# Two layers of attention and experts on one core: layer two's expert tiles processed in twos, and half of their down weights fetched from HBM

## The chip, the cores and the metric

One core of a Trainium2 chip runs the whole program. The metric is the device time in microseconds; lower is better. Engines are called by the profile's names: PE is TensorE (PEld its weight loads), DVE is VectorE, ACT is ScalarE, POOL is GpSimd, SP is SyncE, which here only issues DMAs.

## The reference

Two layers with residuals on 1024 tokens of 256 elements, all in fp32. With ln for the layer norm:

```
x = x + attn0(ln(x)) * silu(experts0(ln(x)))
x = x + attn1(ln(x)) * silu(experts1(ln(x)))
```

Layer one (n = 0 in the code) has 16-head causal attention and 16 experts with 256 hidden units. Layer two (n = 1) has a linear attention of its own and 32 experts with 96 hidden units, of which each token takes the best four, beside a shared one:

```
topw, topi = top_k(softmax(x @ router_w), 4);  topw /= sum(topw)
hmid = silu(x @ w_gate[e]) * (x @ w_up[e])          # per chosen expert e
routed = sum over e of topw[e] * (hmid @ w_down[e])
shared = silu(x @ ws_gate) * (x @ ws_up) @ ws_down
```

## The kernel before

The program is written engine by engine, and each engine runs its instructions in the order in which they are written; semaphores alone tie the engines together. The change lies in layer two's expert tiles, the stretch from 285 to 385 us.

Tokens are sorted by expert into 48 tiles of 128 rows. In layer two a tile is two parts of 64 rows, and each part has its own expert. All of a tile's matmuls with weights therefore come in pairs: one for rows 0 to 63 with the first part's expert, one for rows 64 to 127 with the second part's, side by side on 64 columns of the array each. The turns (transposes by a matmul with the identity) use the whole array. One tile takes these steps:

- POOL gathers the tile's rows by an indirect DMA from HBM into one of four slots (`gather`, L524).
- PE turns the tile (`turn`, L1034, two turns), and ACT copies it out of PSUM (`turn`, L699).
- PE does gate and up (`up`, L1052 for the first part, L1054 for the second). The first part's weights are read in place in `experts`, where all experts lie in SBUF. The second part's were copied by DVE into one of two slots (`copy_gate_up`, L1550).
- ACT does the SiLU (`gate`, L711), DVE multiplies (`gate`, L1539), PE turns the result (`turn_h`, L1065), DVE copies it out (`turned`, L1562).
- PE does the down product (`down`, L1087 and L1089); the second part's down weights were copied by DVE into `wo0_sb` (`copy_down`, L1556).
- ACT weighs the rows out of PSUM (`weigh`, L720), and SP stores them (`store`, L442).

`run_tiles` takes a list of (lag, every, work) for each engine and writes the program: at step u it places the work of tile u - lag for every entry, in the order of the list. A lag is thus a distance in tiles.

Beside the tiles run 8 rows' worth of layer two's attention: DVE adds three biases (`row_bias`, L1572), ACT applies the SiLU to v and u (`row_silu`, L750), and POOL makes the gains and shifts (`gate_row`, L565 and L567). POOL's part is not in `run_tiles`; it is written between the gathers:

```python
for t in range(4, s.NT):
    gather(t)               # waits for turn t - 4: xgT_done >= t - 3
    ...
    if s.n == 1 and t >= 8 and (t - 8) % 6 == 0:
        gate_row((t - 8) // 6)
...
def gate_row(i):
    ...
    po.wait_ge(s_e, i + 1)  # s_e is raised by row_silu(i) on ACT
    po.tensor_tensor(shift1[i // 4][:, i % 4, :], u1r[:, i, :], lnb_sb[:, :], ALU.mult)
    po.wait_ge(s_rows, 2 * i + 1)
    po.tensor_tensor(u1r[:, i, :], u1r[:, i, :], lng_sb, ALU.mult)
```

ACT's list has row_silu as (3, 6): its row i stands at step 6i + 3. After the tiles PE goes on with the shared expert (`shared_up`, L1249).

## Time and profile before

| what | us |
|---|---|
| median of 3 runs (lowest to highest) | 451.26 (450.57 to 452.19) |
| the profiled execution: its own time | 450.31 |
| its span | 448.5 |
| PE, DVE, ACT, POOL busy | 431.4, 339.2, 237.7, 228.2 |

The span is the time from the first to the last instruction of the profiled execution; the time is that of the whole execution and 1.8 us longer. Busy times overlap, since the engines run side by side. A matmul's end in the trace is modelled, so distances on PE are read from start to start. Every fp32 matmul with weights is two instructions, while a turn is one.

### The profile page before, as it was taken

To read this page: it belongs to the slowest core of one execution; us is meant where nothing else is said; L and a number is where in the kernel's file an instruction comes from. 1 tells how busy PE (TensorE), PEld (TensorE's weight loads), DVE (VectorE), ACT (ScalarE), POOL (GpSimd) and SP (SyncE) were. 2 spreads that over 40 slices of the span, in tenths; PEclk is the share of its full clock that TensorE was granted. 3 is DMA by queue.
4 is the path that set the end of the run, shared out by engine and by line. 5 is a ranking of instruction groups with operands and counts; after the bars stand their busy time and mean duration, and the time that the engine had idled before them with its cause. 6 is when DMAs were issued, how large, how long until landed. Compare 5 with 4: busy or idle time off the path is not lost.

```text
span 448.5 us, 10373 instructions
## 1 busy us (share of the span) xinstructions
PE 431.4 (96%) x3213; PEld 313.5 (70%) x3213; DVE 339.2 (76%) x1191; ACT 237.7 (53%) x620; POOL 228.2 (51%) x224
## 2 busy tenths in 40 slices
PE   8999999999999999799999899999999999999996
PEld 4857899889999999566667685554554545466684
DVE  5886789988877666789999988676666666444896
ACT  3373233344433444899999726445555555722821
POOL 2123678777743330478865100676666663377730
PEclk9899999999999999799999999999999999999999
DMA  7947989789899994289778770234444443233322
GB/s 238 405 143 271 310 269 289 237 252 295 293 306 299 304 300 140 71 194 226 159 171 226 267 233 1 72 115 126 136 133 129 131 137 100 83 105 104 97 72 70
DMA packets 42276, 84.20 MB, mean 188 GB/s; under 512 B 7136, under 2 KB 27104, under 8 KB 41584
## 3 DMA queue, kind: packets, MB, share of 16 engines
q1 hardware_dynamic: 30656, 60.99, 40.9%
q0 software_dynamic: 9936, 20.85, 18.1%
q10 hardware_dynamic: 1632, 1.71, 1.2%
q8 instruction: 28, 0.46, 0.4%
q14 instruction: 24, 0.20, 0.1%
HBM read 65.81 MB, written 15.60 MB: 182 GB/s over the span
## 4 chain that ended last, share of the span: by engine, by line
PE 81%; DVE 12%; DMA 2%; issue 2%; SPq 1%; ACT 1%; POOL 0%; DVEq 0%
PE ps L1046 14%; PE ps L1052 8%; PE ps L1083 7%; PE ps L1249 6%; PE ps L1087 6%; PE ps L1034 5%; PE ps L1172 5%; PE ps L1147 3%; PE ps L886 3%; PE ps L902 3%; PE ps L1260 3%; PE ps L1065 3%; PE ps L905 2%; PE ps L1217 2%; DMA experts<-in_gu 2%
## 5 line engine op out<-in xcount | busy, mean ns | idle before, releaser
L524 POOL DMA_INDIRECT til<-xn_rows,gidx x95 | 95.5, 1005 | 112.6 <-PE ps L1034 67.7
L1046 PEld LDWEIGHTS ps<-til,experts 128*128 128x128 f32 x752 | 90.9, 192 | 6.2 <-DVE til L1525 3.4
L1046 PE MATMUL ps<-til,experts 128*128 128x128 f32 x752 | 91.9, 275 | 2.2 <-DVE til L1525 1.5
L699 ACT ACTIVATE til<-ps 128x256 f32<-128x256 f32 x95 | 36.4, 383 | 104.2 <-PE ps L1034 103.4
L773 ACT ACTIVATE til<-til,mxs 128x128 f32<-128x128 f32 (+1 forms) x128 | 48.9, 451 | 0.0
L1083 PE MATMUL ps<-experts,til 128*128 x188 | 48.4, 381 | 0.0
L720 ACT ACTIVATE til<-ps,wtile 128x256 f32<-128x256 f32 x95 | 44.5, 469 | 2.0 <-PE ps L1089 1.7
L1601 DVE CUSTOM_DVE_ANT_0 til<-ps,cst 128x128 f32<-128x128 f32 (+1 forms) x128 | 37.8, 352 | 5.2 <-PE ps L1147 4.4
L1052 PE MATMUL ps<-experts,til 128*64 x192 | 41.4, 338 | 0.0
L1034 PE MATMUL ps<-cst,til 128*128 128x128 f32 x190 | 38.8, 286 | 0.0
L1034 PEld LDWEIGHTS ps<-cst,til 128*128 128x128 f32 x190 | 21.9, 142 | 18.5 <-issue 18.4
L1083 PEld LDWEIGHTS ps<-experts,til 128*128 128x128 f32 x188 | 32.1, 190 | 2.8 <-issue 0.3
L1172 PE MATMUL ps<-cst,til 128*128 128x128 f32 x192 | 29.1, 291 | 4.5 <-DVE til L1610 3.5
L1522 DVE TENSOR_SCALAR til<-ps,bcol 128x128 f32<-128x128 f32 x47 | 16.4, 348 | 21.8 <-PE ps L1046 21.6
L587 POOL DMA_INDIRECT rou<-sorted_rows,slotu x16 | 20.2, 1261 | 22.6 <-DMA sorted_rows<-til 17.4
L1172 PEld LDWEIGHTS ps<-cst,til 128*128 128x128 f32 x192 | 21.7, 147 | 13.9 <-issue 9.6
L1089 PE MATMUL ps<-wo,til 96*64 96x256 f32 x96 | 31.0, 404 | 0.0
L1087 PE MATMUL ps<-experts,til 96*64 x96 | 31.0, 404 | 0.0
L1527 DVE SCALAR_TENSOR_TENSOR til<-til 128x256 f32<-128x256 f32 x47 | 28.4, 604 | 1.6
L1052 PEld LDWEIGHTS ps<-experts,til 128*64 128x64 f32 x192 | 22.4, 136 | 9.9 <-issue 7.9
L1533 DVE TENSOR_TENSOR til<-til 128x256 f32<-128x256 f32 x47 | 27.1, 576 | 2.6 <-ACT til L705 0.5
L705 ACT ACTIVATE til<-til 128x256 f32<-128x256 f32 x47 | 19.6, 417 | 17.3 <-DVE til L1523 17.2
(232 smaller groups left out, 930.8 us busy)
## 6 DMA issues: line engine op xcount, KB each, us to landing
experts<-in_gu SPq DMA_DIRECT2D x47, 512.0 KB
sorted_rows<-til SPq DMA_DIRECT2D x95, 128.0 KB, 1.7
experts<-in_gu SPq DMA_DIRECT2D x8, 768.0 KB
experts<-in_dn SPq DMA_DIRECT2D x4, 1024.0 KB, 12.2
experts<-in_dn SPq DMA_DIRECT2D x8, 384.0 KB
til<-xn_rows,gidx POOLq DMA_INDIRECT x95, 3.1
experts<-att SPq DMA_DIRECT2D x44, 32.0 KB
xr<-in_x SPq DMA_DIRECT2D x2, 512.0 KB, 4.3
```

The source lines that it names most:

```text
L524: po.indirect_dma_start(xg[:, t % 4, :], None, xn_dram[s.n], bass.IndirectOffsetOnAxis(ap=gidx[:, t:t + 1], axis=0))\
L699: ac.activation(xgT[:, j % 2, :, :], ps[:, j % 2, 0:D].rearrange("p (k t) -> p k t", k=KD), ACT.Copy)\
L720: ac.activation(ybuf[:, j, :], ps[:, 6 + j % 2, 0:D], ACT.Copy, scale=wtile[:, t:t + 1])\
L773: ins = ac.activation(pr[h % len(pr)][:, cols], pr[h % len(pr)][:, cols], ACT.Exp, bias=mxs[:, h % len(pr), tt:tt + 1], scale=-1.0)
L1034: mm = pe.transpose(ps[:, j % 2, k * P:(k + 1) * P], xg[:, j, k * P:(k + 1) * P], ident)
L1046: mm = pe.matmul(ps[:, b0, m * P:(m + 1) * P], gw[:, j, k * w + m * P:k * w + (m + 1) * P], xgT[:, j % 2, k, :], start=(k == 0), stop=(k = ...
L1052: pe.matmul(ps[0:HALF_ROWS, b0, 0:w], xgT[:, j % 2, k, 0:HALF_ROWS], gu[:, bass.ds(e * (KD * w) + k * w, w)], start=(k == 0), stop=(k == K ...
L1083: mm = pe.matmul(ps[:, 6 + j % 2, 0:D], hT[0:s.FP, j % 2, k, :], dn[0:s.FP, bass.ds(e * (s.KF * D) + k * D, D)], start=(k == 0), stop=(k = ...
L1087: pe.matmul(ps[0:HALF_ROWS, 6 + j % 2, 0:D], hT[0:F1, j % 2, 0, 0:HALF_ROWS], dn[0:F1, bass.ds(e * D, D)], start=True, stop=True)
L1089: mm = pe.matmul(ps[HALF_ROWS:P, 6 + j % 2, 0:D], hT[0:F1, j % 2, 0, HALF_ROWS:P], dn_second[j % 2], start=True, stop=True)
L1172: mm = pe.transpose(ps[:, 4 + h % 2, n * P:(n + 1) * P], pr[h % len(pr)][:, n * P:(n + 1) * P], ident)
L1601: ve.tensor_tensor_reduce(out=pr[h % len(pr)][:, cols], in0=ps[:, h % 4, cols], in1=maskz[:, (1 - tt) * P:2 * P], scale=1.0, scalar=3.0e38 ...
```

## The change

Layer two's tiles go in pairs. `run_double_tiles` writes 24 steps, and a step's unit is a pair of tiles p (tiles 2p and 2p + 1). On PE a step is now: turn both tiles of pair u, turn both hidden tiles of pair u - 2, gate and up of pair u - 1, down of pair u - 2. ACT's copy, ACT's SiLU, DVE's product and DVE's copy take both tiles in one instruction; `weigh` stays one for each tile, now with a lag of two pairs. `row_silu` is (3, 3) and `row_bias` (0, 3), (1, 3), (2, 3), counted in pairs. The two slots of the second part's gate and up weights become four, in the space of `xn`, which is free once its rows are stored and turned. DVE's 48 copies of down weights are gone: SP fetches each tile's second-part down weights (96 rows of 1 KB) from HBM into one of four slots, four tiles ahead, one fetch after each store. The eight `place_weights` of PE and their columns on DVE stand in two steps of pairs (four each) in place of three steps of tiles. POOL's program is not touched.

```diff
-        dn_second = [wo0_sb[0:F1, n, :] for n in range(2)]
+        xgT1 = til[:, 1024:2048].rearrange("p (s c k t) -> p s c k t", s=2, c=2, k=KD)
+        rows_h = til[:, 2048:2560].rearrange("p (s c n) -> p s c n", s=2, c=2)
+        sig1 = til[:, 2560:3072].rearrange("p (s c n) -> p s c n", s=2, c=2)
+        hT1 = til[0:F1, 3584:4096].rearrange("p (s c t) -> p s c t", s=2, c=2)
+        xn_free = xn[:, :, :].rearrange("p t n -> p (t n)")
+        gu_second = [xn_free[:, n * 384:(n + 1) * 384] for n in range(4)]
+        dn_second = [wo0_sb[0:F1, n, :] for n in range(2)] + [xn_free[0:F1, 1536 + n * D:1536 + (n + 1) * D] for n in range(2)]
...
+        def run_double_tiles(stages):
+
+            run_steps(NT1 // 2, NT1 // 2, stages)
...
+            of_second = [sp.alloc_register(f"second_down_of{j}") for j in range(4)]
+
+            def fetch_down(t):
+
+                if t == 0:
+                    sp.wait_ge(L[1].lists, 2)
+                    sp.wait_ge(s_wo, BATCH)
+                    sp.wait_ge(L[1].xT_done, NTT)
+                    sp.wait_ge(L[1].xn_stored, 16 * NTT)
+                if t % 4 == 0:
+                    sp.load(of_second, texi[0:1, HALF_ROWS + t:HALF_ROWS + t + 4])
+                e = sp.snap(of_second[t % 4], min_val=0, max_val=E1 - 1)
+                if t >= 4:
+                    sp.wait_ge(L[1].y_done, t - 3)
+                sp.dma_start(dn_second[t % 4], dn1[:, bass.ds(e, 1), :].rearrange("p o n -> p (o n)")).then_inc(L[1].dn_full[t // 2 % 2], 16)
...
+                    if s.n == 1 and 2 <= t and t + 2 < s.NT:
+                        fetch_down(t + 2)
...
+            for t in range(4):
+                fetch_down(t)
...
+                def turn_two(p, j):
+                    ac.wait_ge(s.xgT_done, 2 * p + 2)
+                    if p >= 2:
+                        ac.wait_ge(s.gu_done, 2 * p - 2)
+                    ac.activation(xgT1[:, p % 2, :, :, :], ps[:, p % 2, :].rearrange("p (c k t) -> p c k t", c=2, k=KD), ACT.Copy)\
+                      .then_inc(s.xgT_ready, 1)
...
+                def gate_two(p, j):
+                    ac.wait_ge(s.gu_done, 2 * p + 2)
+                    if p >= 2:
+                        ac.wait_ge(s.h_ready, p - 1)
+                    ac.activation(sig1[:, p % 2, :, 0:F1], ps[:, 2 + p % 2, 0:4 * F1].rearrange("p (c n) -> p c n", c=2)[:, :, 0:F1], ACT.Silu)\
+                      .then_inc(s.sig_ready, 1)
+
+                def weigh_two(p, j):
+                    for t in (2 * p, 2 * p + 1):
+                        weigh(t, t % 4)
...
-                    run_tiles(s, [(0, 1, turn), (0, 1, last_wide), (4, 1, weigh), (1, 1, gate)], [(3, 6, row_silu)])
+                    run_double_tiles([(0, 1, turn_two), (0, 1, last_wide), (1, 1, gate_two), (2, 1, weigh_two), (3, 3, row_silu)])
...
+                def turn_two(p, j):
+                    if p >= 2:
+                        pe.wait_ge(s.xgT_ready, p - 1)
+                    for c in range(2):
+                        t = 2 * p + c
+                        pe.wait_ge(s.xg_full[t % 4], (t // 4 + 1) * 16)
+                        for k in range(KD):
+                            mm = pe.transpose(ps[:, p % 2, c * D + k * P:c * D + (k + 1) * P], xg[:, t % 4, k * P:(k + 1) * P], ident)
+                        mm.then_inc(s.xgT_done, 1)
+
+                def up_two(p, j):
+                    if p >= 2:
+                        pe.wait_ge(s.h_ready, p - 1)
+                    pe.wait_ge(s.xgT_ready, p + 1)
+                    w = 2 * F1
+                    for c in range(2):
+                        t = 2 * p + c
+                        at = slice(c * w, (c + 1) * w)
+                        pe.wait_ge(s.gu_copied, t + 1)
+                        e = expert(t)
+                        for k in range(KD):
+                            pe.matmul(ps[0:HALF_ROWS, 2 + p % 2, at], xgT1[:, p % 2, c, k, 0:HALF_ROWS], gu[:, bass.ds(e * (KD * w) + k * w, w)],
+                                      start=(k == 0), stop=(k == KD - 1))
+                            mm = pe.matmul(ps[HALF_ROWS:P, 2 + p % 2, at], xgT1[:, p % 2, c, k, HALF_ROWS:P], gu_second[t % 4][:, k * w:(k + 1) * w],
+                                           start=(k == 0), stop=(k == KD - 1))
+                        mm.then_inc(s.gu_done, 1)
+
+                def turn_h_two(p, j):
+                    if p == 0:
+                        pe.wait_ge(s.wide_read, NTT)
+                    pe.wait_ge(s.h_ready, p + 1)
+                    if p >= 2:
+                        pe.wait_ge(s.hT_ready, p - 1)
+                    for c in range(2):
+                        mm = pe.transpose(ps[0:F1, 4 + p % 2, c * P:(c + 1) * P], rows_h[:, p % 2, c, 0:F1], ident)
+                    mm.then_inc(s.hT_done, 1)
+
+                def down_two(p, j):
+                    if p >= 2:
+                        pe.wait_ge(s.y_ready, 2 * p - 2)
+                    if p == 1:
+                        pe.wait_ge(s.lists, 3)
+                    pe.wait_ge(s.hT_ready, p + 1)
+                    for c in range(2):
+                        t = 2 * p + c
+                        at = slice(c * D, (c + 1) * D)
+                        if c == 0:
+                            pe.wait_ge(s.dn_full[p % 2], (p // 2 + 1) * 32)
+                        e = expert(t)
+                        pe.matmul(ps[0:HALF_ROWS, 6 + p % 2, at], hT1[:, p % 2, c, 0:HALF_ROWS], dn[0:F1, bass.ds(e * D, D)],
+                                  start=True, stop=True)
+                        mm = pe.matmul(ps[HALF_ROWS:P, 6 + p % 2, at], hT1[:, p % 2, c, HALF_ROWS:P], dn_second[t % 4],
+                                       start=True, stop=True)
+                        mm.then_inc(s.y_done, 1)
...
-                    for i in (((0, 1, 2), (3, 4), (5, 6, 7), ()), ((0, 1, 2, 3), (4, 5), (6, 7), ()))[s.n][t] if t < 4 else ():
+                    for i in (((0, 1, 2), (3, 4), (5, 6, 7), ()), ((0, 1, 2, 3), (4, 5, 6, 7), (), ()))[s.n][t] if t < 4 else ():
...
-                    run_tiles(s, [(0, 1, turn), (0, 1, begin), (1, 1, up), (1, 1, weights), (0, 4, experts), (2, 1, turn_h), (3, 1, down)])
+                    run_double_tiles([(0, 1, turn_two), (0, 1, begin), (2, 1, turn_h_two), (0, 2, experts_of_four), (1, 1, up_two), (1, 1, weights),
+                                      (2, 1, down_two)])
...
-                    for i in ((range(6), (6, 7), ()), (range(4), (4, 5), (6, 7)))[s.n][t] if t < 3 else ():
+                    for i in ((range(6), (6, 7), ()), (range(4), (4, 5, 6, 7), ()))[s.n][t] if t < 3 else ():
                         weight_columns(i)
-                    if t == 3:
...
+                def gate_two(p, j):
+                    ve.wait_ge(s.sig_ready, p + 1)
+                    if p >= 2:
+                        ve.wait_ge(s.hT_done, p - 1)
+                    ve.tensor_tensor(rows_h[:, p % 2, :, 0:F], sig1[:, p % 2, :, 0:F],
+                                     ps[:, 2 + p % 2, 0:4 * F].rearrange("p (c n) -> p c n", c=2)[:, :, F:2 * F], ALU.mult).then_inc(s.h_ready, 1)
...
-                def copy_down(t, j):
-                    if t >= 2:
-                        ve.wait_ge(s.y_done, t - 1)
-                    e = ve.snap(second[t // 4 % 2][j], min_val=0, max_val=s.E - 1)
-                    ve.tensor_copy(dn_second[t % 2], dn1_sb[:, bass.ds(e * D, D)]).then_inc(s.dn_copied, 1)
...
+                    for t in (2 * p, 2 * p + 1):
+                        if t >= 4:
+                            ve.wait_ge(s.gu_done, t - 3)
+                        e = ve.snap(second[t // 4 % 2][t % 4], min_val=0, max_val=s.E - 1)
+                        ve.tensor_copy(gu_second[t % 4], gu1_sb[:, bass.ds(e * (KD * 2 * F), KD * 2 * F)]).then_inc(s.gu_copied, 1)
+
+                def turned_two(p, j):
+                    ve.wait_ge(s.hT_done, p + 1)
+                    if p >= 2:
+                        ve.wait_ge(s.y_done, 2 * p - 2)
+                    ve.tensor_copy(hT1[:, p % 2, :, :], ps[0:F, 4 + p % 2, 0:2 * P].rearrange("p (c t) -> p c t", c=2)).then_inc(s.hT_ready, 1)
...
-                    run_tiles(s, [(-1, 1, copy_gate_up), (2, 1, turned), (1, 1, gate), (1, 1, copy_down), (0, 1, weights(s))],
-                              [(0, 6, row_bias(0)), (1, 6, row_bias(1)), (2, 6, row_bias(2))])
+                    run_double_tiles([(0, 1, copy_gate_up), (0, 1, weights(s)), (2, 1, turned_two), (1, 1, gate_two),
+                                      (0, 3, row_bias(0)), (1, 3, row_bias(1)), (2, 3, row_bias(2))])
```

The order that results, first on PE in the middle of the tiles, before. L1087 and L1089 are down, L1034 the turn of a tile, L1052 and L1054 gate and up, L1065 the turn of a hidden tile; ISA rows set the registers with an expert's number.

```order
L1080 ISA [waits second_down_copied,hT_ready,weighted_ready1]
L1087 MATMUL ps<-experts,til 64x256
L1089 MATMUL ps<-wo,til 64x256
L1034 MATMUL ps<-cst,til 128x128 [waits xgT_ready1,gathered1_1]
L1034 MATMUL ps<-cst,til 128x128
L1050 ISA [waits second_gate_up_copied,xgT_ready1,hidden_ready1]
L1052 MATMUL ps<-experts,til 64x192
L1054 MATMUL ps<-bias_bf,til 64x192
L1052 ISA
L1052 MATMUL ps<-experts,til 64x192
L1054 MATMUL ps<-bias_bf,til 64x192
L1065 MATMUL ps<-cst,til 96x128 [waits hT_ready,hidden_ready1]
```

The same stretch of PE in the changed kernel. L1124 and L1126 are down, L1082 turns tiles, L1109 turns hidden tiles.

```order
L1073 ISA [waits second_down_0,hT_ready,weighted_ready1]
L1124 MATMUL ps<-experts,til 64x256
L1126 MATMUL ps<-wo,til 64x256
L1073 ISA
L1124 MATMUL ps<-experts,til 64x256
L1126 MATMUL ps<-wo,til 64x256
L1082 MATMUL ps<-cst,til 128x128 [waits gathered1_2,xgT_ready1]
L1082 MATMUL ps<-cst,til 128x128
L1082 MATMUL ps<-cst,til 128x128 [waits gathered1_3]
L1082 MATMUL ps<-cst,til 128x128
L1109 MATMUL ps<-cst,til 96x128 [waits hT_ready,hidden_ready1]
L1109 MATMUL ps<-cst,til 96x128
```

Four turns of tiles and two of hidden tiles now stand in a row, and after them come gate and up of two tiles and down of two tiles.

Next ACT at the first SiLU of a row (L750), before. L699 copies a turned tile, L711 is the tiles' SiLU, L720 weighs.

```order
L699 ACTIVATE til<-ps 128x256 [waits gate_up_done1,gathered_turned1]
L711 ACTIVATE til<-ps 128x96 [waits hidden_ready1,gate_up_done1]
L750 ACTIVATE att<-att 128x2x256 [waits z_ready]
L699 ACTIVATE til<-ps 128x256 [waits gate_up_done1,gathered_turned1]
L720 ACTIVATE til<-ps,wtile 128x256 [waits lists_owners_weights1,down_done1]
L711 ACTIVATE til<-ps 128x96 [waits hidden_ready1,gate_up_done1]
L699 ACTIVATE til<-ps 128x256 [waits gate_up_done1,gathered_turned1]
L720 ACTIVATE til<-ps,wtile 128x256 [waits down_done1]
```

The same place in the changed kernel: L732 copies turned tiles, L744 is the tiles' SiLU, L758 weighs, L788 is the row's SiLU.

```order
L758 ACTIVATE til<-ps,wtile 128x256 [waits lists_owners_weights1,down_done1]
L758 ACTIVATE til<-ps,wtile 128x256 [waits down_done1]
L732 ACTIVATE til<-ps 128x512 [waits gate_up_done1,gathered_turned1]
L744 ACTIVATE til<-ps 128x2x96 [waits hidden_ready1,gate_up_done1]
L758 ACTIVATE til<-ps,wtile 128x256 [waits down_done1] x2
L788 ACTIVATE att<-att 128x2x256 [waits z_ready]
L732 ACTIVATE til<-ps 128x512 [waits gate_up_done1,gathered_turned1]
L744 ACTIVATE til<-ps 128x2x96 [waits hidden_ready1,gate_up_done1]
```

Before, row 0's SiLU stood ahead of the first weighing. Now it stands behind the weighings of pair 0 and pair 1, that is of tiles 0 to 3.

Last POOL, from its second gather on, in the changed kernel (before, the rows are the same with other line numbers). L550 is a gather, L591 and L593 are the two products of `gate_row`; the semaphore rows_gated is s_e.

```order
L550 DMA til<-xn_rows,gidx 128x256 x3
L550 DMA til<-xn_rows,gidx 128x256 [waits gathered_turned1] x5
L591 TENSOR_TENSOR rou<-att,lnb 128x256 [waits rows_gated,lists_owners_weights1,tables1_in]
L593 TENSOR_TENSOR att<-att,experts 128x256 [waits row_shifts_gains]
L550 DMA til<-xn_rows,gidx 128x256 [waits gathered_turned1] x6
L591 TENSOR_TENSOR rou<-att,lnb 128x256 [waits rows_gated]
L593 TENSOR_TENSOR att<-att,experts 128x256 [waits row_shifts_gains]
```

The first row of this fence is gathers 1 to 3, the second gathers 4 to 8; then come row 0's products, and gather 9 is the first of the six after them.

## Rows read from the trace of the kernel before

**Rows 1.** The page's chain that ended last: shares of the span by engine.

```profile
PE 81%; DVE 12%; DMA 2%; issue 2%; SPq 1%; ACT 1%; POOL 0%; DVEq 0%
```

**Rows 2.** Busy time by stretch, in the middle of the tiles: columns as named.

```profile
core 0: us, PE busy (x) PEld busy (x) DVE busy (x) ACT busy (x) POOL busy (x), PEclk, DMA share, GB/s
...
320.00:360.00 40.00, 40.00 (x302) 20.22 (x300) 24.89 (x91) 21.64 (x63) 25.93 (x28) 1.00 0.43 133
```

**Rows 3.** Timeline of PE, one tile's round: start us, us, engine, line, operation.

```profile
329.72 0.44 PE L1034 MATMUL ps<-cst,til 128*128 128x128 f32 x2
...
330.30 0.33 PE L1052 MATMUL ps<-experts,til 128*64 x1
...
330.63 0.33 PE L1052 MATMUL ps<-experts,til 128*64 x1
...
331.72 0.44 PE L1034 MATMUL ps<-cst,til 128*128 128x128 f32 x2
```

**Rows 4.** Timeline at the last tiles, where gate and up follow down directly.

```profile
381.40 0.38 PE L1087 MATMUL ps<-experts,til 96*64 x1
...
381.62 0.33 PE L1052 MATMUL ps<-experts,til 128*64 x1
```

**Rows 5.** The chain in order of time: start us, us, what (here two turns).

```profile
287.12 0.22 PE ps L1034 x2
```

**Rows 6.** Timeline of the tiles' first microseconds, all engines.

```profile
281.91 1.05 POOL L524 DMA_INDIRECT til<-xn_rows,gidx  x1 [18.01 <-DVE texi L1435]
...
285.02 0.38 PE L1034 MATMUL ps<-cst,til 128*128 128x128 f32 x2
...
285.79 1.01 POOL L524 DMA_INDIRECT til<-xn_rows,gidx  x1 [0.30 <-issue]
...
288.08 1.21 PE L933 MATMUL ps<-rou 128*128 128x144 f16 x16
...
297.72 0.44 PE L1034 MATMUL ps<-cst,til 128*128 128x128 f32 x2
```

**Rows 7.** Timeline behind the last down products.

```profile
383.73 0.38 PE L1087 MATMUL ps<-experts,til 96*64 x1
...
384.17 0.47 ACT L720 ACTIVATE til<-ps,wtile 128x256 f32<-128x256 f32 x1 [0.38 <-PE ps L1089]
...
384.73 7.13 PE L1249 MATMUL ps<-att,experts 128*128 128x512 f32 x16
```

**Rows 8.** Timeline of the last row's SiLU and what POOL does on it.

```profile
377.15 0.62 ACT L750 ACTIVATE att<-att 128x512 f32<-128x512 f32 x1
...
377.85 0.73 POOL L565 TENSOR_TENSOR stk<-att,lnb 128x256 f32<-128x256 f32 x1 [4.45 <-ACT att L750]
```

**Rows 9.** Timeline of POOL at one row's products and the next two gathers.

```profile
331.40 0.90 POOL L565 TENSOR_TENSOR rou<-att,lnb 128x256 f32<-128x256 f32 x1
...
333.25 0.98 POOL L524 DMA_INDIRECT til<-xn_rows,gidx  x1
334.53 0.96 POOL L524 DMA_INDIRECT til<-xn_rows,gidx  x1 [0.30 <-PE ps L1034]
```

**Rows 10.** The line of the gathers (L524), 297 to 381 us: from start to landing.

```profile
DMA to landing us min/median/max: 2.7/3.1/4.4
```

**Rows 11.** Busy time by stretch, where the granted clock fell: columns as in rows 2.

```profile
12.00:20.00 8.00, 8.00 (x48) 6.59 (x47) 6.50 (x46) 2.31 (x6) 1.23 (x2) 0.79 1.03 408
181.00:185.00 4.00, 2.29 (x25) 1.34 (x23) 2.93 (x23) 4.00 (x13) 0.28 (x1) 1.00 0.19 66
184.00:194.00 10.00, 9.00 (x76) 6.14 (x76) 6.84 (x39) 8.28 (x24) 7.76 (x6) 0.66 0.39 69
```

**Rows 12.** Costly groups by line, 280 to 400 us: busy us, mean ns, idle before.

```profile
L1556 DVE COPY wo<-experts 96x256 f32 x48 | 15.9, 332 | 2.8 <-PE ps L1089 0.8
...
L711 ACT ACTIVATE til<-ps 128x96 f32<-128x96 f32 x48 | 12.1, 252 | 3.8 <-PE ps L1054 1.2
...
L1539 DVE TENSOR_TENSOR til<-til,ps 128x96 f32<-128x96 f32 x48 | 11.5, 239 | 0.0
```

More of the change, by code:

```diff
@@ L297, in __init__ @@
                     self.gu_copied = sem("second_gate_up_copied")
-                    self.dn_copied = sem("second_down_copied")
+                    self.dn_full = [sem(f"second_down_{j}") for j in range(2)]
                     self.hT_done = sem("hidden_turned")
@@ L348, in run_steps, with run_tiles @@
                         work(v // every, v // every % (body // every))
-        def run_tiles(s, stages, rows=()):
-            body = 8 if s.n else 4
+        def run_tiles(s, stages):
             def slot4(work):
                 return lambda t, j: work(t, t % 4)
-            tile_stages = [(lag, every, slot4(work)) for lag, every, work in stages]
-            run_steps(s.NT, body, tile_stages + (list(rows) if s.n else []))
+            run_steps(s.NT, 4, [(lag, every, slot4(work)) for lag, every, work in stages])
+        def run_double_tiles(stages):
+            run_steps(NT1 // 2, NT1 // 2, stages)
         def run_pairs(stages):
@@ L719, in weigh @@
                         ac.wait_ge(s.lists, 3)
-                    ac.activation(ybuf[:, j, :], ps[:, 6 + j % 2, 0:D], ACT.Copy, scale=wtile[:, t:t + 1])\
+                    y = ps[:, 6 + t % 2, 0:D] if s.n == 0 else ps[:, 6 + t // 2 % 2, t % 2 * D:(t % 2 + 1) * D]
+                    ac.activation(ybuf[:, j, :], y, ACT.Copy, scale=wtile[:, t:t + 1])\
                       .then_inc(s.y_ready, 1)
@@ L1027, in experts, with experts_of_four, expert @@
                     pe.load(now, texi[0:1, g * 4:g * 4 + 4])
+                def experts_of_four(g, j):
+                    pe.load((now, before)[g % 2], texi[0:1, g * 4:g * 4 + 4])
+                def expert(t):
+                    return pe.snap((now, before)[t // 4 % 2][t % 4], min_val=0, max_val=s.E - 1)
+                def turn_two(p, j):
[7 more added lines that the diff above has]
+                        mm.then_inc(s.xgT_done, 1)
@@ L1038, in up, with down @@
                     if t >= 2:
[L1039 removed]
+                        pe.wait_ge(s.u_ready, t - 1)
                     b0, w = 2 + j % 2, 2 * s.F
                     pe.wait_ge(s.xgT_ready, t + 1)
[L1042 to L1050 removed]
+                    pe.wait_ge(s.w_full[j], (t + (4 - j)) * 4)
+                    for m in range(4):
                         for k in range(KD):
[L1052 to L1055 removed]
+                            mm = pe.matmul(ps[:, b0, m * P:(m + 1) * P], gw[:, j, k * w + m * P:k * w + (m + 1) * P],
+                                           xgT[:, j % 2, k, :], start=(k == 0), stop=(k == KD - 1))
                     mm.then_inc(s.gu_done, 1)
[L1058 removed]
+                def down(t, j):
                     if t == 0:
[L1060 to L1069 removed]
                         pe.wait_ge(s.wide_read, NTT)
@@ L1074, in down @@
                         pe.wait_ge(s.lists, 3)
-                    if t == 0 and s.n == 0:
+                    if t == 0:
                         pe.wait_ge(s_dn0, 80)
-                    pe.wait_ge(s.h_ready if s.n == 0 else s.hT_ready, t + 1)
-                    if s.n == 1:
-                        pe.wait_ge(s.dn_copied, t + 1)
+                    pe.wait_ge(s.h_ready, t + 1)
                     e = pe.snap((now if j == 0 else before)[j], min_val=0, max_val=s.E - 1)
-                    if s.n == 0:
-                        for k in range(s.KF):
-                            mm = pe.matmul(ps[:, 6 + j % 2, 0:D], hT[0:s.FP, j % 2, k, :],
-                                           dn[0:s.FP, bass.ds(e * (s.KF * D) + k * D, D)],
-                                           start=(k == 0), stop=(k == s.KF - 1))
-                    else:
-                        pe.matmul(ps[0:HALF_ROWS, 6 + j % 2, 0:D], hT[0:F1, j % 2, 0, 0:HALF_ROWS], dn[0:F1, bass.ds(e * D, D)],
-                                  start=True, stop=True)
-                        mm = pe.matmul(ps[HALF_ROWS:P, 6 + j % 2, 0:D], hT[0:F1, j % 2, 0, HALF_ROWS:P], dn_second[j % 2],
-                                       start=True, stop=True)
+                    for k in range(s.KF):
+                        mm = pe.matmul(ps[:, 6 + j % 2, 0:D], hT[0:s.FP, j % 2, k, :],
+                                       dn[0:s.FP, bass.ds(e * (s.KF * D) + k * D, D)],
+                                       start=(k == 0), stop=(k == s.KF - 1))
                     mm.then_inc(s.y_done, 1)
@@ L1552, in copy_down @@
[L1552 to L1563 removed]
+                        ve.wait_ge(s.xT_done, NTT)
```

96 lines of the change are left out of this document (25 added, 71 removed).

## The prediction

> **What bounds the kernel now.** I read the page first: its chain that ended last is 81% PE [rows 1]. Then the busy times by stretch: in the middle of the tiles PE is busy all of 40 us, while DVE, ACT and POOL are busy 24.9, 21.6 and 25.9, at a granted clock of 1.00 [rows 2]. So PE alone sets the pace there. The timeline shows how: a tile's round on PE takes 331.72 - 329.72 = 2.00 us [rows 3]. Two pairs of gate-and-up instructions start 0.33 us apart, so one takes 0.165 [rows 3]; a pair of down instructions takes 0.22 when gate and up follow directly [rows 4]; a turn takes 0.11 [rows 5]. A round has 4 pairs of gate and up, 2 pairs of down and 3 turns: 0.66 + 0.44 + 0.33 = 1.43 us. The other 0.57 us is lost where the array goes between whole width and two halves, four times a round. Between down and gate-and-up, both on halves, nothing is lost [rows 4].
>
> **What the pairs take off PE.** A pair of tiles needs 2 x 1.43 = 2.86 us of streaming and has two changes of width in place of eight: 2 x 0.57 / 4 = 0.29. That is 3.15 us, or 3.06 if the streams run as closely as the array's columns allow; I take 3.1 against 4.0 now. Nothing else needs more: the present loads of two tiles are 2.5 us on DVE, 2.2 on ACT and 2.6 on POOL (a tenth of each figure for 40 us and 20 tiles [rows 2]).
>
> **Parts that cost nothing.** DVE's 48 down copies (15.9 us [rows 12]) go, but DVE was not the bound. The fetches from HBM are 48 x 96 KB; they are issued two steps (6 us) before their use, behind stores that SP has to make anyway. If they came late, PE would wait at down; the longest way of a gather was 4.4 us [rows 10], below these 6, so I put nothing in the sum. The hidden turn of a pair waits for ACT's SiLU and DVE's product, now longer than 0.25 and 0.24 us [rows 12], some 0.9 us with the hand-overs; down of the pair before (0.88) and four turns (0.44) cover it. That cover is thin, and 0 to 0.1 us a pair may be lost.
>
> **Start and end.** Gather 3 starts at 285.79, and a gather that started at 281.91 let PE turn at 285.02 [rows 6], 3.1 us later. So pair 1 is turned by 289.1. Gate and up of pair 0 (1.5), placing weights (1.2, [rows 6]), then step 2: turns and gate and up (2.3), placing (1.2), a wait of 0.5 to 1.5 for DVE's sum of the weights and its copy (I take 1.1), down (1.0). Step 3 then begins at 297.4, where the kernel before turned its seventh tile at 297.72 [rows 6]. From there 21 steps of 3.1 end at 362.5; step 24 without turns takes 2.7, step 25 with its two exposed copies 2.0: 367.2. Before, the shared expert began at 384.73 [rows 7]. Without any new wait the change would therefore give 17.5 us.
>
> **The wait that it adds.** POOL's program is the same, but what it waits for has moved. Behind gather 8 + 6i stands row i's work, and it waits for ACT's row SiLU; all later gathers are queued behind it on POOL. In the kernel before, that SiLU stood at tile step 6i + 3, and gather 9 + 6i was wanted at tile step 9 + 6i. Now it stands at pair step 3i + 3, behind the weighing of pair 3i + 1, whose down product ends that very step. Gather 9 + 6i is the second tile of pair 3i + 4, which PE turns at the beginning of the next step. So PE turns one tile and then stands still, seven times (rows 0 to 6; row 7 comes behind all gathers). The price, from the start D of the step's last down pair:
>
> - to the weighing 0.44 (383.73 to 384.17 [rows 7]);
> - two weighings and the SiLU 0.47 + 0.47 + 0.62, less some 0.18 by which neighbours on ACT overlap: 1.4 [rows 7, 8];
> - SiLU's end at 377.77 to POOL at 377.85: 0.08 [rows 8];
> - the row's two products until the next gather starts: 333.25 - 331.40 = 1.85 [rows 9];
> - that gather's landing 3.1 [rows 10].
>
> PE can go on at D + 6.85. It would have been at that turn at D + 0.55, so the stall is 6.3 us. The gathers behind it come 1.28 us apart [rows 9] and are then in time for two steps, until the next row. With the shortest landing, 2.7, the stall is 5.9; with 3.6 for a usual late one, 6.8. Seven stalls: 44 us (41 to 48).
>
> The trace also shows what an idle PE costs afterwards. After 4 us in which PE was busy for 2.29, the granted clock fell from 2.4 to 1.2 GHz, and the mean of 0.66 over 10 us makes 6.8 us at the low level; another low stretch (0.79 over 8 us) makes 3.4 [rows 11]. PE was busy in nearly all of both, and at half speed it loses half of such a stretch: 3.4 or 1.7 us. PE has no stretch without any work for 6 us in this trace at this place, so I bound the cost from below by nothing and from above by 3.4; being idle is more than being half busy, so I take the middle of the two losses seen, 2.55 a stall, 18 us in all. The Trainium skill ("TensorE: Matmul & The Clock Gate", section "Why this matters for your kernels") warns of idle gaps between bursts of matmuls, after which the clock goes back to its lower level; by that rule the clock's term stands, and without it the sum is 477.
>
> **Sum**, against the profiled execution's own 450.3 us (0.95 below the median of the runs): 450.3 - 17.5 + 44.1 + 17.9 = 494.8. I forecast 495.
>
> **Rivals.**
> - *The clock stays up.* Then only the stalls count: 477. For it: the granted clock stayed at 1.00 all through these tiles [rows 2]. Against: it fell where PE was idle for less than half of 4 us [rows 11].
> - *No stall worth the name, so faster.* The place is POOL's wait for row i's SiLU, the price 17.5 us gained, 433. It decides by the stall's size: below 17.5 / 7 = 2.5 us each the change gains. For it: DVE has finished that row's biases a step earlier, and ACT is idle for almost half of its time [rows 2]. Against: ACT takes its work in the written order, and the two products and the landing alone, 1.85 + 3.1, are above 2.5 [rows 9, 10].
> - *The change doesn't do what it says:* the 0.57 us a round is not the change of width but hangs on each group of matmuls. A pair then takes up to 4.0 us, the 17.5 are not gained, and the time is 512. Against it speaks down to gate-and-up without a loss [rows 4].
> - *The clock stays low from stall to stall.* Each of seven cycles of three steps then runs its 9.3 us of PE work at half speed, 65 us in place of 18: 542. Against it: both low stretches ended while PE was working [rows 11]. The same page (section "Part 4: PE-mode transpose") says that transposes don't count as work for the clock in the way other matmuls do, which would keep it low longer; but the tiles before have three turns a round and kept 1.00 [rows 2].
>
> **How the numbers follow.** The forecast, stall and clock both, has a chance of 0.70; the clock stays up 0.15; no stall 0.06; no gain by the pairs 0.05; low from stall to stall 0.04. The range takes in the first two with their bounds: from 474 (477 with slightly shorter landings) to 507 (stalls of 6.8 and a clock loss of 3.4 a stall give 504, and 3 more for the thin cover). It leaves out the other three and half the spread of their edges, some 0.2. A change of 0.3% is about what a measurement of this kernel can tell from none. Faster by more: 0.06; within it 0.01; slower by more 0.93.
>
> **What would show it.** In the changed kernel's trace: the tiles' steps 3.1 us on PE between stalls (right), near 4 (the third rival); seven gaps of about 6.3 us on PE, each in the middle of a pair's four turns and each ended by a gather; POOL idle before the row's first product and released by ACT's SiLU; a granted clock below 1.00 after the gaps. The forecast is wrong if POOL's row products are never released late by ACT, or if the gaps are below 2.5 us.

## The result, and the profile after

The changed kernel takes 493.33 us (median of 10 runs, 489.87 to 494.93) against 450.54 (447.51 to 452.19) for the kernel before: a ratio of 1.0945 [1.0911, 1.0978]. Its profiled execution took 491.95 us, with a span of 490.2. Forecast were 495 us and a range of 474 to 507.

From the page: PE's busy tenths and PE's granted clock in 40 slices, the chain that ended last by engine, and the fetches into two of the four slots among the DMA issues (KB each, median us to landing; the row for the other two, wo<-in_dn, reads alike):

```profile
PE   8899899999999989999989995955955785899996
PEclk9999999999999997999999999778877977899999
...
PE 69%; DVE 14%; DMA 8%; issue 3%; POOL 3%; ACT 2%; SPq 1%; DVEq 0%; ACTq 0%; POOLq 0%
...
xn<-in_dn SPq DMA_DIRECT2D x24, 96.0 KB, 2.0
```

PE's share of the chain fell from 81% to 69%, DMA's rose from 2% to 8% [rows 1]. From slice 25 on PE has fives where it had nines, and the clock sevens and eights. The waits of 285 to 430 us name what stops it (engine, line, what it waited for: us in total, times, longest):

```profile
PE ps L1082 <- DMA til<-xn_rows,gidx: 39.7, 8, 5.7
...
POOL stk L591 <- ACT att L788: 29.8, 4, 11.4
POOL rou L591 <- ACT att L788: 27.6, 4, 8.5
...
PE ps L1124 <- DMA xn<-in_dn: 1.6, 1, 1.6
```

PE's turns (L1082) wait for gathers: 39.7 us, all but 0.6 of them in seven waits of some 5.6. POOL's first row product (L591) waits for ACT's SiLU (L788) eight times; the eighth row comes behind all gathers. One of the seven gaps in order of time, first PE (start us, us, engine, line, operation, idle before and releaser):

```profile
298.21 0.66 PE L1082 MATMUL ps<-cst,til 128*128 128x128 f32 x4
...
301.01 0.38 PE L1124 MATMUL ps<-experts,til 96*64 x1
...
301.33 0.44 PE L1082 MATMUL ps<-cst,til 128*128 128x128 f32 x2
...
307.50 0.69 PE L1082 MATMUL ps<-cst,til 128*128 128x128 f32 x2 [5.73 <-DMA til<-xn_rows,gidx]
...
312.83 0.66 PE L1082 MATMUL ps<-cst,til 128*128 128x128 f32 x4
...
315.95 0.66 PE L1082 MATMUL ps<-cst,til 128*128 128x128 f32 x4
```

then ACT in the same stretch:

```profile
301.45 0.84 ACT L758 ACTIVATE til<-ps,wtile 128x256 f32<-128x256 f32 x2 [0.53 <-PE ps L1126]
302.18 0.63 ACT L788 ACTIVATE att<-att 128x512 f32<-128x512 f32 x1
```

and POOL:

```profile
293.56 0.96 POOL L550 DMA_INDIRECT til<-xn_rows,gidx  x1 [0.30 <-issue]
302.98 0.72 POOL L591 TENSOR_TENSOR rou<-att,lnb 128x256 f32<-128x256 f32 x1 [8.47 <-ACT att L788]
303.78 0.72 POOL L593 TENSOR_TENSOR att<-att,experts 128x256 f32<-128x256 f32 x1
304.64 0.98 POOL L550 DMA_INDIRECT til<-xn_rows,gidx  x1
```

Read it from the end. PE turns the second tile at 307.50; its rows were gathered at 304.64; POOL could not begin that gather before the two row products (302.98, 303.78), and these waited 8.47 us for the SiLU of 302.18; ACT could not begin the SiLU before the weighings of 301.45, which needed the down product of 301.01. PE stops for want of a gather that stands on POOL behind work that waits for PE's own last product. Between gaps a pair's step is 315.95 - 312.83 = 3.12 us, against 2 x 2.00 before [rows 3].

The clock behind the gap, by stretch (the stretch, its us, busy times of PE, PEld, DVE, ACT, POOL, then the granted clock, the DMA share and GB/s):

```profile
306.00:310.00 4.00, 2.50 (x14) 1.81 (x16) 0.42 (x1) 0.60 (x1) 3.09 (x4) 0.50 0.33 102
310.00:312.00 2.00, 2.00 (x14) 1.31 (x12) 0.22 (x1) 0.33 (x1) 0.62 (x1) 0.50 0.47 131
312.00:314.00 2.00, 2.00 (x16) 1.20 (x14) 1.27 (x5) 1.05 (x3) 0.46 (x1) 0.85 0.00 0
```

The lower level lasts from about 305.8 to 312.6; some 5.1 us of that PE works, and half of it, 2.5 us, is lost. The seven gaps are not alike: from start to start they are 5.95, 5.76, 5.85, 5.79, 5.87, 5.74 and 5.71 us longer than two turns (40.7 in all), and what follows, from the awaited turn to the next step, takes 5.33, 5.09, 4.93, 4.52, 4.63, 4.74 and 4.81 us, where the full clock needs 3.12 - 0.22 = 2.90. At the end of the tiles there is one more, smaller loss:

```profile
423.64 0.42 PE L1124 MATMUL ps<-experts,til 96*64 x1 [1.62 <-DMA xn<-in_dn]
...
424.66 7.54 PE L1324 MATMUL ps<-att,experts 128*128 128x512 f32 x13
```

The last down product waits 1.62 us for its weights, the clock falls to a mean of 0.66 over 425 to 430 us, and from the shared expert's start to the end of the execution it takes 491.95 - 424.66 = 67.3 us, against 450.31 - 384.73 = 65.6 before [rows 7].

### The profile page after: what moved, and what is told of

It is laid out like the page before. It is cut to its first block, busy times and chain, and to the rows that moved or that the text cites. A ratio compares the mean times of both kernels' runs of the same rounds, so it can differ in the third digit from the quotient of the medians.

```text
span 490.2 us, 10179 instructions
## 1 busy us (share of the span) xinstructions
PE 428.7 (87%) x3213; PEld 326.1 (67%) x3213; DVE 318.5 (65%) x1095; ACT 230.2 (47%) x572; POOL 223.1 (46%) x224
## 4 chain that ended last, share of the span: by engine, by line
PE 69%; DVE 14%; DMA 8%; issue 3%; POOL 3%; ACT 2%; SPq 1%; DVEq 0%; ACTq 0%; POOLq 0%
PE ps L1146 13%; PE ps L1096 8%; PE ps L1162 6%; PE ps L1324 6%; PE ps L1247 5%; DMA til<-xn_rows,gidx 5%; PE ps L1124 4%; PE ps L1222 3%; PE ps L940 3%; PE ps L1335 3%; PE ps L1082 3%; PE ps L924 2%; DMA experts<-in_gu 2%; PE ps L1135 2%; PE ps L1292 1%
## 5 line engine op out<-in xcount | busy, mean ns | idle before, releaser
L550 POOL DMA_INDIRECT til<-xn_rows,gidx x95 | 92.1, 970 | 110.2 <-PE ps L1135 42.2
L1082 PE MATMUL ps<-cst,til 128*128 128x128 f32 x96 | 19.3, 312 | 39.8 <-DMA til<-xn_rows,gidx 39.7
L758 ACT ACTIVATE til<-ps,wtile 128x256 f32<-128x256 f32 x95 | 42.2, 470 | 18.7 <-PE ps L1126 18.7
L725 ACT ACTIVATE til<-ps 128x256 f32<-128x256 f32 x47 | 18.0, 384 | 65.7 <-PE ps L1135 64.9
L1096 PE MATMUL ps<-experts,til 128*64 x192 | 45.3, 390 | 0.2 <-ACT til L732 0.2
L1098 PE MATMUL ps<-xn,til 128*64 128x192 f32 x192 | 45.3, 390 | 0.0
L1082 PEld LDWEIGHTS ps<-cst,til 128*128 128x128 f32 x96 | 10.5, 150 | 51.8 <-DMA til<-xn_rows,gidx 42.6
L1635 DVE COPY til<-ps 96x256 f32<-96x256 f32 x24 | 10.1, 420 | 48.7 <-PE ps L1109 48.2
L1096 PEld LDWEIGHTS ps<-experts,til 128*64 128x64 f32 x192 | 28.9, 162 | 11.3 <-issue 5.9
L1614 DVE TENSOR_TENSOR til<-til,ps 128x192 f32<-128x192 f32 x24 | 8.5, 353 | 39.8 <-ACT til L744 39.8
L1247 PE MATMUL ps<-cst,til 128*128 128x128 f32 x192 | 29.3, 292 | 4.4 <-DVE til L1682 3.5
L732 ACT ACTIVATE til<-ps 128x512 f32<-128x512 f32 x24 | 14.3, 598 | 39.4 <-PE ps L1082 39.4
L1247 PEld LDWEIGHTS ps<-cst,til 128*128 128x128 f32 x192 | 21.8, 147 | 13.8 <-issue 9.6
L1324 PE MATMUL ps<-att,experts 128*128 128x512 f32 x64 | 30.3, 623 | 0.0
```

Source lines behind the costliest of these rows:

```text
L550: po.indirect_dma_start(xg[:, t % 4, :], None, xn_dram[s.n], bass.IndirectOffsetOnAxis(ap=gidx[:, t:t + 1], axis=0))\
L758: ac.activation(ybuf[:, j, :], y, ACT.Copy, scale=wtile[:, t:t + 1])\
L1082: mm = pe.transpose(ps[:, p % 2, c * D + k * P:c * D + (k + 1) * P], xg[:, t % 4, k * P:(k + 1) * P], ident)
L1096: pe.matmul(ps[0:HALF_ROWS, 2 + p % 2, at], xgT1[:, p % 2, c, k, 0:HALF_ROWS], gu[:, bass.ds(e * (KD * w) + k * w, w)], start=(k == 0), st ...
L1098: mm = pe.matmul(ps[HALF_ROWS:P, 2 + p % 2, at], xgT1[:, p % 2, c, k, HALF_ROWS:P], gu_second[t % 4][:, k * w:(k + 1) * w], start=(k == 0) ...
L1247: mm = pe.transpose(ps[:, 4 + h % 2, n * P:(n + 1) * P], pr[h % len(pr)][:, n * P:(n + 1) * P], ident)
```

## The experiments

My theory after this profile: seven gaps, each made by POOL's queue (a row's products ahead of gathers that PE needs), cost 41 us, and the clock behind them some 14 to 18; without them the pairs give 17 us. The rivals: that the gaps have another cause, that the clock costs little, that the pairs gain nothing, and, later, that the fetches are not free. The times of the kernel before in the same sets of runs were 450.61 (first four experiments) and 450.15 (last three).

### POOL's row work later

```diff
-                    if s.n == 1 and t >= 8 and (t - 8) % 6 == 0:
-                        gate_row((t - 8) // 6)
+                    if s.n == 1 and t >= 13 and (t - 13) % 6 == 0:
+                        gate_row((t - 13) // 6)
...
             gather_tiles(L[1])
+            gate_row(NTT - 2)
             gate_row(NTT - 1)
```

> The changed kernel, with POOL's products of row i moved from behind gather 8 + 6i to behind gather 13 + 6i (the last two rows behind all gathers). Theory A (POOL's wait for the row's SiLU holds back gather 9 + 6i, and the low clock follows from it): the seven gaps vanish, the clock stays at 1.00, and the time is the one forecast for the pairs alone, 433 us (430 to 438). Rival B (the gathers are late for another reason: the DMA queues carry the added fetches, or the pairs want their rows sooner than four slots can give): the gaps stay in some form and the time stays above 470.

Measured: 444.73 us (443.48 to 446.82), a ratio of 0.9896 [0.9829, 0.9964]. The gaps are gone (one wait for a gather is left, 0.9 us at the start) and the granted clock is 1.00 in the tiles. That confirms the cause: moving two instructions a row by five gathers on POOL takes 48.6 us off. But 433 was expected, and 11 us are missing. PE's waits of 285 to 375 us say where to look:

```profile
PE ps L1125 <- DMA wo<-in_dn: 3.7, 7, 0.7
PE ps L1125 <- DMA xn<-in_dn: 1.9, 3, 1.0
...
PE ps L1083 <- DMA til<-xn_rows,gidx: 0.9, 1, 0.9
```

Now down waits for its fetched weights. SP's queue between two pairs:

```profile
328.85 0.32 SPq L456 DMA_DIRECT2D wo<-in_dn  x1
330.53 0.35 SPq L464 DMA_DIRECT2D sorted_rows<-til  x1
331.47 0.32 SPq L456 DMA_DIRECT2D xn<-in_dn  x1
331.85 0.41 SPq L464 DMA_DIRECT2D sorted_rows<-til  x1
332.51 0.33 SPq L456 DMA_DIRECT2D xn<-in_dn  x1
```

A pair's last down product, at 329.60, frees two slots. But the store (330.53) stands first on SP and waits for ACT's weighing at 330.03; each fetch stands behind a store, so the two start 1.9 and 2.9 us after the slots are free. A fetch started at 328.85, and the down product that it feeds began at 332.50, after a wait of 0.26 us for it. Two theories are left: the fetches themselves are too slow, or only SP's order is wrong. The experiments with DVE's copies and with SP's order take that up.

### ACT's SiLU first in its step

```diff
-                    run_double_tiles([(0, 1, turn_two), (0, 1, last_wide), (1, 1, gate_two), (2, 1, weigh_two), (3, 3, row_silu)])
+                    run_double_tiles([(3, 3, row_silu), (0, 1, turn_two), (0, 1, last_wide), (1, 1, gate_two), (2, 1, weigh_two)])
```

> The changed kernel, with ACT's row SiLU at the beginning of its step in place of behind the two weighings. Theory A: the SiLU can start some 0.5 us into the step (it waits for DVE's biases of the step before), so gather 9 + 6i starts 2.7 us into it and lands at 5.6, where PE wants it at 3.4: gaps of about 2.2 us, 7 x 2.2 = 15 us, 433 + 15 = 448 if the clock stays up, up to 460 if it falls. Rival B (late for another reason): no change, 493.

Measured: 471.26 us (468.86 to 472.17), 1.0454 [1.0386, 1.0522]. The direction is right, since the cause sits where the theory has it, but less is gained than forecast, and the time is 11 us above the upper end of what I expected:

```profile
298.80 0.84 ACT L758 ACTIVATE til<-ps,wtile 128x256 f32<-128x256 f32 x2 [2.95 <-PE ps L1126]
299.53 0.63 ACT L788 ACTIVATE att<-att 128x512 f32<-128x512 f32 x1
```

The SiLU stands first in its step and still behind the weighings of the step before. It comes 302.18 - 299.53 = 2.65 us earlier by the time of the span, and 3.1 us earlier within its step, which starts at 298.69 here and at 298.21 there. PE's first wait shrinks from 5.73 to 3.39 us, 0.8 less than that, because PE's turn comes 3.64 us after its gather's start here and 2.86 there. The seven gaps make 20.4 us. I had looked at the place in the step and not at what closes the step before.

### The kernel before, with the same late SiLU

```diff
-                    run_tiles(s, [(0, 1, turn), (0, 1, last_wide), (4, 1, weigh), (1, 1, gate)], [(3, 6, row_silu)])
+                    run_tiles(s, [(0, 1, turn), (0, 1, last_wide), (4, 1, weigh), (1, 1, gate)], [(8, 6, row_silu)])
```

> The kernel before, with the row's SiLU placed at tile step 6i + 8 in place of 6i + 3, nothing else. Theory A: the kernel before gets the same illness: gather 9 + 6i starts about 4.2 us into step 6i + 8, lands at 7.1, and is wanted at 2.0: gaps of about 5 us, 7 x 5 = 36 us, and with the clock's 2.3 each 502 us (485 to 508). Rival B (the pairs or the fetches make the gaps): 450.5, no change.

Measured: 520.28 us, the median of 511.82, 518.3, 522.26 and 540.4, all above the expected range. Their mean granted clocks are 0.915, 0.901, 0.891 and 0.845, so the spread goes with the clock. The late SiLU alone, without pairs and without fetches, stops the kernel before in the same way: PE waits seven times for gathers, 33.2 us in all. That is 4.7 a gap and as expected. The clock is not: of the profiled execution 518.3 - 450.6 - 33.2 = 34.5 us remain for it, 4.9 a gap. PE's turns and the clock behind the first gap:

```profile
308.59 0.69 PE L1034 MATMUL ps<-cst,til 128*128 128x128 f32 x2 [4.90 <-DMA til<-xn_rows,gidx]
312.12 0.69 PE L1034 MATMUL ps<-cst,til 128*128 128x128 f32 x2
...
319.19 0.69 PE L1034 MATMUL ps<-cst,til 128*128 128x128 f32 x2
322.27 0.44 PE L1034 MATMUL ps<-cst,til 128*128 128x128 f32 x2
```

```profile
308.00:312.00 4.00, 3.41 (x15) 1.51 (x15) 0.72 (x3) 1.00 (x3) 2.85 (x4) 0.51 0.43 130
312.00:316.00 4.00, 4.00 (x19) 1.81 (x17) 1.10 (x5) 1.00 (x3) 0.94 (x1) 0.50 0.34 102
...
320.00:324.00 4.00, 4.00 (x28) 1.96 (x26) 1.67 (x7) 1.92 (x6) 0.00 (x0) 0.78 0.12 37
```

Three rounds run at 3.53 us in place of 2.00 and a fourth at 3.08, and the clock stays at its lower level through some 13 us of steady work (308.59 to about 321.8), where in the changed kernel it ended after 5.1 us of work. It is not so behind every gap. Behind the fourth (PE goes on at 374.61) all rounds take 3.53 us until the next gap; behind the fifth (400.18) one round does and the next takes 2.00:

```profile
376.00:396.00 20.00, 19.88 (x86) 8.20 (x82) 6.51 (x25) 5.86 (x18) 3.08 (x4) 0.50 0.21 65
...
404.00:410.00 6.00, 6.00 (x47) 3.03 (x45) 3.00 (x13) 3.00 (x9) 0.95 (x1) 1.00 0.31 100
```

### The gaps filled with matmuls

Each gap gets 50 bf16 matmuls of 256 columns on ones, into the half of PSUM that the second tile's turns overwrite; what the kernel computes is unchanged.

```diff
+                        if c == 1 and p >= 4 and (p - 4) % 3 == 0:
+                            for _ in range(50):
+                                pe.matmul(ps[:, p % 2, D:2 * D], ones_bf[:, :], ones_bf[:, :].unsqueeze(1).broadcast_to([P, 2, P]), start=True, stop=True)
                         pe.wait_ge(s.xg_full[t % 4], (t // 4 + 1) * 16)
```

> The changed kernel, with 50 matmuls of ones in bf16 (256 columns, about 0.11 us each, 5.45 us together) put on PE ahead of each of the seven waits, into the half of the PSUM bank that the awaited turns then write. They fit into the gap of 5.95 us. Theory A (a part of the loss is the clock): the clock stays at 1.00 behind the gaps, and each cycle of three steps takes 3 x 3.12 + 5.95 = 15.3 us in place of the 17.3 to 17.9 seen: 493.3 - 7 x 2.3 = 477 (475 to 482). Rival C (the low clock has another cause than the empty gap, or costs nothing since the next wait absorbs it): 493.

Measured: 479.93 us (478.76 to 481.5), 1.0656 [1.0587, 1.0724]. The gather comes as late as before, but PE goes on at full speed:

```profile
301.38 5.62 PE L1082 MATMUL ps<-ones_bf 128*128 128x256 bf16 x50
307.24 0.44 PE L1085 MATMUL ps<-cst,til 128*128 128x128 f32 x2 [0.23 <-DMA til<-xn_rows,gidx]
```

The granted clock is 1.00 from 285 to 411 us. Filling the gaps takes 493.33 - 479.93 = 13.4 us off, 1.9 a gap. That is a net figure: PE here waits 3.8 us for fetches, against 2.1 in the changed kernel, which is also 1.7 of the 2.9 us above the 477 expected. The clock alone therefore costs somewhat more than 13.4.

### The fetches replaced by DVE's copies (on top of the later row work)

```diff
-                            pe.wait_ge(s.dn_full[p % 2], (p // 2 + 1) * 32)
+                            pe.wait_ge(s.dn_copied, 2 * p + 2)
...
+                def copy_down_two(p, j):
+                    if p == 0:
+                        ve.wait_ge(s_wo, BATCH)
+                    for t in (2 * p, 2 * p + 1):
+                        if t >= 4:
+                            ve.wait_ge(s.y_done, t - 3)
+                        e = ve.snap(second[t // 4 % 2][t % 4], min_val=0, max_val=s.E - 1)
+                        ve.tensor_copy(dn_second[t % 4], dn1_sb[:, bass.ds(e * D, D)]).then_inc(s.dn_copied, 1)
...
```

SP's `fetch_down` and its calls are taken out, and DVE's list gets copy_down_two behind gate_two.

> The kernel with POOL's row products behind gather 13 + 6i (444.7 us, where 433 was forecast), and in it the second part's down weights copied by DVE again, two copies behind each pair's product, into the same four slots; SP fetches none. Theory D (the missing 11 us are PE waiting for the fetches, which SP can only issue behind its stores): PE's waits ahead of down vanish and the time is 434 us (431 to 438). Rival E (the missing 11 us are the thin cover of the hidden turns, or PE's own pace): 444, or more, since DVE then has two copies more in each step.

Measured: 440.28 us (438.46 to 443.0), 0.9793 [0.9764, 0.9821], 4.5 below the same with fetches (measured in another set of runs) and 6 above what I expected. PE no longer waits for down weights, but the copies brought a wait of their own. POOL's first product of a row in 300 to 365 us here, first the group of four (line, engine, operation, count, busy us, mean ns), then the seventh product (start us, us):

```profile
L571 POOL TENSOR_TENSOR rou<-att,lnb 128x256 f32<-128x256 f32 x4 | 6.0, 1500 | 0.1
...
364.00 0.73 POOL L571 TENSOR_TENSOR stk<-att,lnb 128x256 f32<-128x256 f32 x1 [1.64 <-ACT att L769]
```

and in the next experiment, which is without DVE's copies:

```profile
L592 POOL TENSOR_TENSOR rou<-att,lnb 128x256 f32<-128x256 f32 x4 | 3.0, 739 | 0.1
```

POOL's product takes 1500 ns in place of 739, POOL is busy 52.1 of these 65 us in place of 45.6, and PE waits again for gathers (2.1 us in 285 to 375 us, against 0.9). The two kernels differ in SP's fetches as well as in DVE's copies, but within the first of them the six products that ran beside DVE's copies or bias add took 1.07 to 1.66 us, and the seventh, with DVE idle from 364.02 to 365.18, took 0.73. So it is DVE's work beside them. The Trainium skill ("GPSIMD Engine Reference", section "1. Specifications") says that GpSimd's interfaces to SBUF are shared with VectorE, with contention where VectorE's instruction has two SBUF inputs or runs in a two-port performance mode. The times agree with that; in which mode the copies ran, no trace here shows.

### SP fetches ahead of its stores (on top of the later row work)

```diff
+                    if s.n == 1 and 2 <= t and t % 2 == 0 and t + 2 < s.NT:
+                        fetch_down(t + 2)
+                        fetch_down(t + 3)
                     if t >= 2:
                         store(t - 2, (t - 2) % 4)
-                    if s.n == 1 and 2 <= t and t + 2 < s.NT:
-                        fetch_down(t + 2)
```

> The kernel with POOL's row products behind gather 13 + 6i, and in it SP issues a pair's two fetches ahead of the pair's two stores in place of one behind each store. Theory D (the fetches come late because SP issues them 1.9 and 2.9 us behind the down product that frees their slots): they start some 1.5 us earlier, PE's waits ahead of down shrink to nothing or nearly, and the time is 434 us (431 to 438). Rival F (the fetches are late because they take long on the DMA queues, or wait behind the gathers' traffic): less than a third of the 11 us comes back, 441 or more.

Measured: 437.9 us (435.82 to 438.71), 0.9722 [0.97, 0.9745]: the best of all, 2.8% faster than the kernel before. No instruction of PE between 285 and 375 us waits for a fetch any more. Here the fetches cost PE nothing once they start when the slot is free and not when a store has gone. The shared expert begins at 370.71 us, against 378.09 with SP's old order and 384.73 before [rows 7]. PE's steps:

```profile
297.45 0.66 PE L1084 MATMUL ps<-cst,til 128*128 128x128 f32 x4
...
300.57 0.66 PE L1084 MATMUL ps<-cst,til 128*128 128x128 f32 x4
...
303.69 0.66 PE L1084 MATMUL ps<-cst,til 128*128 128x128 f32 x4
...
307.23 0.44 PE L1084 MATMUL ps<-cst,til 128*128 128x128 f32 x2
```

Two steps are 3.12 us and the third is 3.54. DVE in that one:

```profile
303.58 0.95 DVE L1646 TENSOR_TENSOR att<-att,b 128x256 f32<-128x256 f32 x1
304.46 1.21 DVE L1631 COPY xn<-experts 128x384 f32 x2
305.58 0.41 DVE L1637 COPY til<-ps 96x256 f32<-96x256 f32 x1
```

Beside POOL's two row products (303.50 to 305.12) DVE's bias add takes 0.95 us where it otherwise takes 0.42, and its two copies of gate and up take 1.21 where they otherwise take 0.62 to 0.68. The copy of the turned hidden tiles stands behind both, and down begins just after it, at 306.22. This is read from the timeline alone; no run moved the bias add.

### The turns taken apart again (on top of the last)

On PE the tiles' turns move between gate-and-up and down, apart from the hidden tiles' turns, so that a step changes width four times in place of two.

```diff
-                    run_double_tiles([(0, 1, turn_two), (0, 1, begin), (2, 1, turn_h_two), (0, 2, experts_of_four), (1, 1, up_two), (1, 1, weights),
+                    run_double_tiles([(2, 1, turn_h_two), (1, 1, up_two), (0, 1, turn_two), (0, 1, begin), (0, 2, experts_of_four), (1, 1, weights),
                                       (2, 1, down_two)])
```

ACT's list gets gate_two ahead of turn_two to match.

> The kernel of e6_fetch_first, with the turns no longer together on PE: a step is the two hidden turns, gate and up, the four turns of tiles, down (ACT's SiLU is put ahead of its copy to match). Tiles still go in pairs, and every instruction is the same. Theory G (the gain of the pairs is the changes of width saved): four changes a pair in place of two cost 2 x 0.57 / 4 = 0.29 us a pair, 24 x 0.29 = 7 us more than e6_fetch_first. Rival H (the gain comes from longer runs of the same kind or from fewer waits, not from the width): within 2 us of e6_fetch_first.

Measured: 440.32 us (439.22 to 442.65), 0.9787 [0.9763, 0.981]. From 300 to 340 us PE is busy all the time and every step has the same length:

```profile
306.64 0.66 PE L1084 MATMUL ps<-cst,til 128*128 128x128 f32 x4
...
308.24 0.42 PE L1111 MATMUL ps<-cst,til 128*96 128x128 f32 x2
...
310.05 0.66 PE L1084 MATMUL ps<-cst,til 128*128 128x128 f32 x4
```

A step is 3.41 us where it was 3.12: 0.29 for two more changes of width, 0.145 each. The whole grows by 2.4 us only (4.2 by the profiled executions), not by the 7 expected nor by 21 x 0.29 = 6: the step bears theory G out, the total lies near rival H's bound. The timelines explain that, because the 0.42 us of every third step are gone, 3 us in all: down no longer comes so close behind DVE's copy. The total by itself would not decide between the two.

## Why the prediction was right, step by step

**The stall, right.** Forecast were seven gaps of 6.3 us, each in the middle of a pair's four turns. There are seven, of 5.71 to 5.95, 5.8 on average. The parts of the first, 307.50 - 301.55 = 5.95: POOL's two products 304.64 - 302.98 = 1.66 us, not 1.85 [rows 9]; from the gather's start to PE's turn 2.86, not 3.1 [rows 10]; the rest 0.05 longer. The later row work removed the gaps, and the late SiLU alone produced them in the kernel before, so this cause is shown.

**The clock, right in kind, too large in size.** The term was 2.55 us a gap, 17.9 in all. The seven stretches behind the gaps are 2.43 us longer than 2.90 behind the first and 1.6 to 2.2 behind the others, 13.7 in all or 2.0 a gap, and PE waits for nothing in them. The filled gaps, measured by themselves, give 13.4 net. The account of the whole leaves nothing over: from 298.21, 21 steps of 3.12, the gaps of 40.7, the clock's 13.7, one step 0.7 longer (350.51 to 354.33, with a wait of 0.47 for a fetch) and 5.75 for the last two steps end at 424.6; the shared expert began at 424.66. Of the rivals, "the clock stays up" (477) is what the kernel with filled gaps does (479.93); and "low from stall to stall" is out for this kernel, since the next step began 312.83 - 307.50 = 5.3 us after the gap and took 3.12 again. It is not out for every rhythm: in the kernel before with the late SiLU it happened once, from 374.61 to 400.18.

**The pairs, right.** Forecast 3.1 us a step, measured 3.12. That the 0.57 us a round hang on the change of width was an inference from one row [rows 4]; the turns taken apart confirm it with 0.29 for two changes where 2 x 0.57 / 4 = 0.29 was forecast. The Trainium skill ("TensorEngine Tiling (Array Packing)", section "Key Properties") says that changing the tiling mode drains the TensorE. The runs show a cost of 0.145 us a change, which agrees with that; the drain itself no trace here shows. The rival "doesn't do what it says" is out.

**The start, 0.8 late.** Step 3 began at 298.21, forecast 297.4.

**The fetches, wrong.** "Issued two steps (6 us) before their use" and "nothing in the sum" were wrong. I compared a landing with the time from slot to slot and left SP's queue out. A slot is free for two steps less a pair's down products (0.88), 5.3 us, and a fetch starts 1.9 to 2.9 us into that, behind stores that wait for ACT. In the changed kernel this shows only as two waits (0.47 us and, before the last down product, 1.62) and as 1.7 us of slower clock behind the second; by the timeline, because SP catches up in the gaps. Take the gaps away and it costs 378.09 - 370.71 = 7.4 us.

**The sum.** 494.8 forecast, 491.95 profiled: -3.4 for the stalls, -4.1 for the clock in the tiles, +0.8 for the start, +0.7 for the one long step, +1.0 for the last two steps (5.75 for 4.7, with the wait for the last fetch in them), +1.7 for the clock behind that wait and +0.4 for 3.12 in place of 3.1 leave -2.9. Each of these is read by itself from the trace. The close result is in part luck: the stalls and the clock were put 7.5 us too high, and costs that the sum left out or had too small took 4.6 of that back.

**The gain that was there.** With the gaps gone the change gains: 444.73 at first, 437.9 with SP's order put right, where the sum without a stall gave 433. By the profiled executions it is 436.31 against 432.8, and all 3.5 us lie ahead of the shared expert (370.71 for 367.2). Seven steps, every third, are 0.1 to 0.6 us longer, 2.9 in all. This is not the "thin cover" of the prediction: in the tiles' steady part no turn of hidden tiles waits for DVE's product. It is the next hand-over, down behind DVE's copy, and what delays that copy is POOL's and DVE's work side by side, which the prediction did not consider.

## What to carry to other kernels

When a unit of work is doubled, every fixed distance between queues has to be looked at again: work interleaved by another count (here POOL's row products, counted in gathers) keeps its place while what it waits for moves, and everything queued behind it comes late. Ask of each such wait what stands behind it in its queue and whether the one waited for needs that, and of a prefetch when its slot is free, what stands ahead of it in its queue, and only then how long it takes. One stall can hide a second: after each repair read the waits again.
